# Context sums in units of four key tiles, and query rows placed by copies from PSUM

## What was changed

Query rows: a matmul with the plain query weights (`wqc_s`, in the unit `k`) gives the queries once; ScalarE rounds them to a head (`q_heads`, 128 columns in place of 512), and a second set of matmuls (`q_spread`, constant signs) adds the head with its signs to the rows of the full queries in the same PSUM bank. ScalarE (`q_place`) and, for the first two chunks, VectorE (`q_place_v`) copy the finished rows from PSUM straight to `qop`; no transfer is left for them. The keys' first transfers wait for the head alone. Filler matmuls write another bank, and 20 warm-up matmuls run in place of 8. `later_params` grows by 638 columns. Context sums: a unit covers two pairs of key tiles, and there are four buffers of exponentials in place of three. The scheduler's estimates follow.

```diff
-WARM_UP = 8
+WARM_UP = 20
...
+PLACED_BY_ACT = (2, 2, 4, 4)
+PLACED = [(sum(PLACED_BY_ACT[:c + 1]), HG * (c + 1) - sum(PLACED_BY_ACT[:c + 1])) for c in range(NC)]
...
+SUMS = [(m, m + 1) for m in range(0, len(PAIRS), 2)]
+LAST_SUM = [max(n for n, (m, _) in enumerate(SUMS) if PAIRS[m][0] == c) for c in range(NCTX)]
...
-NB = 3
+NB = 4
...
-        pe("q", c, 0.85, ("turned1", c), *if_(c, ("q_rests", c - 1)))
-        pe("k", c, 0.43, ("turned1", c), ("q", c), *if_(c, ("k_rests", c - 1)))
-        pe("v", c, 0.43, ("turned1", c), ("k", c), *if_(c, ("v_out", c - 1)))
-        act("q_heads", c, 0.7, ("q", c), *if_(c, ("q_rows", c - 1)))
-        act("k_heads", c, 0.27, ("k", c))
+        pe("q", c, 0.9, ("turned1", c), *if_(c, ("q_place", c - 1)), *if_(0 < c <= 2, ("q_place_v", c - 1)))
+        pe("q_spread", c, 0.4, ("q_heads", c), ("q", c))
+        pe("k", c, 0.68, ("turned1", c), *if_(c, ("k_rests", c - 1), ("q_heads", c - 1)))
+        pe("v", c, 0.45, ("turned1", c), ("k", c), ("q", c), ("v_out", c - 1) if c else ("values_out", NC - 1))
+        if c == 0:
+            act("signs", c, 0.5, ("values_out", 0))
+        act("q_heads", c, 0.22, ("k", c), *if_(c, ("q_spread", c - 1)))
+        act("q_place", c, 0.5 * PLACED_BY_ACT[c], ("q_spread", c), ("signs", 0), ("zero_queries", 0), ("zero_queries", 1))
+        if PLACED_BY_ACT[c] < HG:
+            dve("q_place_v", c, 0.6 * (HG - PLACED_BY_ACT[c]), ("q_spread", c), ("zero_queries", 0), ("zero_queries", 1))
+        act("k_heads", c, 0.3, ("k", c))
         act("v_out", c, 0.27, ("v", c), )
-        dve("q_rests", c, 0.62, ("q_heads", c), *if_(c, ("q_rows", c - 1)))
...
-LATER_COLS = W + BLOCK + NG * P + 4 * D + EXPERTS + 4
+LATER_COLS = W + BLOCK + NG * P + 4 * D + EXPERTS + 2 + D + NG * P
...
-        kparts = sb("kparts", [P, 3, SEQ])
-        qparts = sb("qparts", [P, NG, WQ])
+        kparts = sb("kparts", [P, 2, SEQ])
+        signs_s = sb("signs_s", [P, NG * P])
...
+        def head_rows(c, i):
+
+            rows = slice(ROWS * i, ROWS * (i + 1))
+            return qop[rows, :, i, c * WQ:(c + 1) * WQ].bitcast(F32R), bQ[rows, :].rearrange("p (g q) -> p g q", g=NG)
...
-                    sp.wait_ge(sem("k_rests"), c + 1)
+                    sp.wait_ge(sem("k_heads"), c + 1)
                     for r, part in enumerate(KEY_PARTS):
+                        if part:
+                            sp.wait_ge(sem("k_rests"), c + 1)
                         sp.dma_start(kop[r::4, :, keys], kparts[:, part, keys]).then_inc(k_rows_in[c], 16)
...
-                def q_rests(c):
-
-                    dve.wait_ge(sem("q_heads"), c + 1)
-                    if c:
-                        dve.wait_ge(q_rows_in[c - 1], HG * 16)
-                    v.scalar_tensor_tensor(qparts[:, :, :].bitcast(F32R), bQ.rearrange("p (g q) -> p g q", g=NG), is_rest,
-                                           qhead, ALU.mult, ALU.subtract).then_inc(sem("q_rests"), 1)
+                def q_place_v(c):
+                    dve.wait_ge(sem("q_spread"), c + 1)
+                    if c == 0:
+                        for n in range(2):
+                            dve.wait_ge(sem(f"zero_queries{n}"), 1)
+                    for i in range(PLACED_BY_ACT[c], HG):
+                        v.tensor_copy(*head_rows(c, i)).then_inc(sem("q_place_v"), 1)
...
-                def q_rows(c):
+                def signs(_):
+                    act.wait_ge(sem("later_params_loaded"), 16)
+                    a.copy(signs_s[:, :].bitcast(F32R), signs_f).then_inc(sem("signs"), 1)
+
+                def q_place(c):
+                    act.wait_ge(sem("q_spread"), c + 1)
                     if c % 2 == 0:
                         for n in (c, c + 1):
                             act.wait_ge(sem(f"zero_queries{n}"), 1)
-                    act.wait_ge(sem("q_rests"), c + 1)
-                    for i in range(HG):
-                        rows = slice(ROWS * i, ROWS * (i + 1))
-                        a.dma_start(qop[rows, :, i % SHARE, c * WQ:(c + 1) * WQ], qparts[rows, :, :])\
-                            .then_inc(q_rows_in[c], 16)
+                    for i in range(PLACED_BY_ACT[c]):
+                        a.copy(*head_rows(c, i)).then_inc(sem("q_place"), 1)
 
                 def turned(c):
...
-                    act.wait_ge(sem("q"), c + 1)
+                    act.wait_ge(sem("k"), c + 1)
                     if c:
-                        act.wait_ge(sem("q_rests"), c)
-                    a.activation(qhead.bitcast(F32R), bQ.rearrange("p (g q) -> p g q", g=NG), ACT.Copy,
-                                 scale=head_sign).then_inc(sem("q_heads"), 1)
+                        act.wait_ge(sem("q_spread"), c)
+                    a.copy(qhead.bitcast(F32R), bK[:, W:W + WQ]).then_inc(sem("q_heads"), 1)
...
-                        act.wait_ge(sem("context"), m - NB + 1)
+                        act.wait_ge(sem("context"), (m - NB) // 2 + 1)
...
-                    values_before, count = n
-                    if values_before:
-                        pe.wait_ge(sem("v_out"), values_before)
+                    keys_before, count = n
+                    if keys_before:
+                        pe.wait_ge(sem("k_rests"), keys_before)
+                        pe.wait_ge(sem("q_heads"), keys_before)
                     for _ in range(count):
-                        t_.matmul(ps[:, 7, 0:FILLER], still[:, :],
+                        t_.matmul(bK[:, 0:FILLER], still[:, :],
                                   still[:, :].unsqueeze(1).to_broadcast([P, FILLER // P, P]), start=True, stop=True)
 
                 def turn(c):
...
+                def q_placed(c):
+                    by_act, by_dve = PLACED[c]
+                    pe.wait_ge(sem("q_place"), by_act)
+                    pe.wait_ge(sem("q_place_v"), by_dve)
+
+                def own_queries(c):
+                    return hT[c % 2].rearrange("p (t b q) -> p t b q", t=CH, b=2)[:, :, 0, :]
+
                 def q_unit(c):
                     if c == 0:
                         pe.wait_ge(sem("later_params_loaded"), 16)
                     pe.wait_ge(sem("turned1"), c + 1)
                     if c:
-                        pe.wait_ge(sem("q_rests"), c)
-                    mine = hT[c % 2].rearrange("p (t b q) -> p t b q", t=CH, b=2)[:, :, 0, :]
+                        q_placed(c - 1)
                     for g in range(NG):
-                        last = t_.matmul(bQ[:, g * WQ:(g + 1) * WQ], wq_s[:, g * P:(g + 1) * P], mine, start=True, stop=True)
+                        last = t_.matmul(bQ[:, g * WQ:(g + 1) * WQ], wq_s[:, g * P:(g + 1) * P], own_queries(c),
+                                         start=g == 0, stop=False)
                     last.then_inc(sem("q"), 1)
 
+                def q_spread(c):
+                    if c == 0:
+                        pe.wait_ge(sem("signs"), 1)
+                    pe.wait_ge(sem("q_heads"), c + 1)
+                    for g in range(NG):
+                        last = t_.matmul(bQ[:, g * WQ:(g + 1) * WQ], signs_s[:, g * P:(g + 1) * P].bitcast(F32R),
+                                         qhead.bitcast(F32R), start=False, stop=g == NG - 1)
+                    last.then_inc(sem("q_spread"), 1)
+
                 def k_unit(c):
+
+                    if c == 0:
+                        pe.wait_ge(sem("later_params_loaded"), 16)
                     pe.wait_ge(sem("turned1"), c + 1)
                     if c:
                         pe.wait_ge(sem("k_rests"), c)
-                    t_.matmul(bK[:, 0:W], wk_s, hT[c % 2], start=True, stop=True).then_inc(sem("k"), 1)
+                        pe.wait_ge(sem("q_heads"), c)
+                    t_.matmul(bK[:, 0:W], wk_s, hT[c % 2], start=True, stop=True)
+                    t_.matmul(bK[:, W:W + WQ], wqc_s, own_queries(c), start=True, stop=True).then_inc(sem("k"), 1)
 
...
-                        pe.wait_ge(q_rows_in[t], HG * 16)
+                        q_placed(t)
...
-                def context(m):
-                    c, j = PAIRS[m]
+                def context(n):
+                    c, j = PAIRS[SUMS[n][0]]
                     g = CONTEXTS[c][0]
-                    if m == 0:
+                    if n == 0:
                         pe.wait_ge(sem("k_rests"), NC)
+                        pe.wait_ge(sem("q_heads"), NC)
                         pe.wait_ge(sem("v_out"), NC)
                         pe.wait_ge(sem("ones"), 1)
                     if j == 0 and c:
                         pe.wait_ge(sem("context_out"), c)
-                    pe.wait_ge(sem("exponential"), LAST_EXP[m] + 1)
-                    at = 0
-                    for jj in (j, j + 1):
-                        first, w = tile_of(c, jj)
-                        for i in range(HG):
-                            last = t_.matmul(pvb[32 * i:32 * i + HD + 1, first:HALF], vop[:, jj, g * HG + i, :],
```

(88 more changed lines are left out.)

12 lines of the change are left out of this document (6 added, 6 removed).

## The program it belongs to

```python
def attn(x, Wq, bq, Wk, bk, Wv, bv, Wo, bo):            # 16 heads of 8
    q, k = (exp(-square((x @ W + b).reshape(b_, s, 16, 8)) / 2) for W, b in ((Wq, bq), (Wk, bk)))
    v = (x @ Wv + bv).reshape(b_, s, 16, 8)
    return (sum(q * k, -1, keepdims=True) * v).reshape(b_, s, 128) @ Wo + bo

def ffn(x, ...):
    h = layernorm(x, ln1_scale, ln1_shift)
    q, k, v = (x @ w).reshape(b, t, 16, 8) ...           # from h
    scores = where(mask, -inf, einsum('bqhd,bkhd->bhqk', q, k))
    x = x + (einsum('bhqk,bkhd->bqhd', softmax(scores / sqrt(8)), v)) @ wo + bo
    h = layernorm(x, ln2_scale, ln2_shift)
    topk_probs = softmax(top_k(h @ gate_w, 2))           # 8 experts
    out = sum over experts e of weight_e * ((silu(h @ w1_e) * (h @ w2_e)) @ w3_e)
    return x + out

x = x + attn(layernorm(x));  x = x + ffn(layernorm(x))   # x: (4, 1024, 128) f32
```

## The kernel as it stood

| what | value |
|---|---|
| time, median of 3 | 167.57 us (167.45 to 167.81) |
| profiled execution: its own time, span of its slowest core (4) | 167.18 us, 165.4 us |
| spans of the 8 cores | 161.9 to 165.4 us |
| TensorE, VectorE, ScalarE, GpSimd busy | 90%, 69%, 56%, 30% |
| chain that ended last: TensorE, VectorE, waits in ScalarE's queue for issues (line 951) | 71%, 11%, 5% |
| TensorE busy, 8 to 50 us | 35.0 of 42 us, 11 us or so of it with line 1102 (filler) in flight |
| TensorE busy, 50 to 142 us | 89.4 of 92 us |
| VectorE busy, 50 to 110 us | 53.2 of 60 us |
| granted clock, 8 to 13 us | 0.50 |

### Its profile

How to read it: one execution, slowest core, us unless ns; L and a number is a source line. 1 busy time by engine, 2 the same in 40 slices (tenths; PEclk the granted TensorE clock), 3 DMA queues, 4 the chain that set the end, 5 groups by cost and what they waited for, 6 DMA issues and landing times.

```text
span 165.4 us, 3575 instructions; the slowest of 8 cores (161.9 to 165.4 us)
## 1 busy us (share of the span) xinstructions
PE 148.3 (90%) x1168; PEld 107.4 (65%) x1168; DVE 114.8 (69%) x426; ACT 92.9 (56%) x214; POOL 49.4 (30%) x81
## 2 busy tenths in 40 slices
PE   7299996699849999999999999999999998889993
PEld 2178785577426565555555666666677797789992
DVE  6664670969949997789999986984221459865663
ACT  6734572414729865653767576795786667233320
POOL 7681110116999980000010021110321345300000
PEclk9957999779999999999999999999999999999998
DMA  4667965131530002200000000000000000010001
GB/s 96 132 274 228 261 273 159 67 97 38 186 97 13 8 8 68 71 0 8 6 0 10 0 4 8 0 2 12 0 4 0 2 4 0 7 29 0 2 0 32
DMA packets 7538, 9.11 MB, mean 55 GB/s; under 512 B 864, under 2 KB 6752, under 8 KB 7136
## 3 DMA queue, kind: packets, MB, share of 16 engines
q1 hardware_dynamic: 5072, 7.51, 14.5%
q10 hardware_dynamic: 2448, 1.38, 3.1%
HBM read 4.70 MB, written 0.26 MB: 30 GB/s over the span
## 4 chain that ended last, share of the span: by engine, by line
PE 71%; DVE 11%; ACTq 5%; issue 4%; ACT 4%; DMA 3%; DVEq 0%
PE ps L1322 13%; PE ps L1200 12%; PE ps L1260 11%; PE ps L1235 11%; PE ps L1344 9%; ACTq L951 5%; DMA xs<-x 3%; PE ps L1102 3%; PE ps L1242 2%; PE ps L1160 2%; DVE unread L767 2%; PE ps L1220 1%; DVE bn L663 1%; PE ps L1120 1%; PE ps L1111 1%
## 5 line engine op out<-in xcount | busy, mean ns | idle before, releaser
L1037 ACT ACTIVATE probs<-ps 128x512 f32<-128x512 f32 (+1 forms) x80 | 42.2, 555 | 16.2 <-PE ps L1242 9.6
L767 DVE CUSTOM_DVE_ANT_0 unread<-ps,hidden_s 128x512 bf16<-128x512 f32 (+1 forms) x64 | 37.2, 614 | 4.3 <-PE ps L1200 4.1
L1200 PE MATMUL ps<-kop,qop 128*128 128x512 f32 (+1 forms) x96 | 37.6, 430 | 1.2 <-DVE rowmax L767 1.0
L1235 PE MATMUL ps<-qop,kop 128*128 128x512 f32 (+1 forms) x80 | 30.9, 415 | 0.2 <-ACT probs L1037 0.2
L642 POOL TENSOR_TENSOR w_s<-shared 128x256 f32<-128x256 f32 x16 | 11.6, 731 | 38.0 <-DVE shared L895 25.7
L1200 PEld LDWEIGHTS ps<-kop,qop 128*128 128x128 f32 x96 | 17.6, 195 | 8.1 <-DVE rowmax L767 4.1
L767 DVE CUSTOM_DVE_ANT_0 unread<-ps,hidden_s,first_max 128x256 bf16<-128x256 f32 (+1 forms) x32 | 18.7, 606 | 3.4 <-PE ps L1200 3.2
L1260 PE MATMUL ps<-probs,vop 128*9 128x256 f32 (+3 forms) x384 | 20.1, 327 | 0.2 <-ACT probs L1037 0.2
L1322 PE MATMUL ps<-h_head,w_head 128*128 128x256 f32 x64 | 19.6, 306 | 0.6 <-DVE w_s L902 0.6
L1235 PEld LDWEIGHTS ps<-qop,kop 128*128 128x128 f32 x80 | 14.9, 190 | 5.0 <-ACT probs L1037 2.6
L1344 PE MATMUL ps<-w_s 128*128 128x128 f32 x128 | 17.3, 278 | 0.8 <-DVE shared L915 0.8
(11 more groups left out here) (130 smaller groups left out, 240.0 us busy)
## 6 DMA issues: line engine op xcount, KB each, us to landing
w_s<-w SPq DMA_DIRECT2D x3, 1024.0 KB, 10.4
kop<-kparts SPq DMA_DIRECT2D x12, 128.0 KB, 2.1
qop<-qparts ACTq DMA_DIRECT2D x16, 64.0 KB, 2.4
hidden_s<-later_params SPq DMA_DIRECT2D x1, 678.0 KB, 5.4
xs<-x SPq DMA_DIRECT2D x4, 128.0 KB, 4.6
kop<-kparts SPq DMA_DIRECT2D x1, 512.0 KB, 6.3
mix_s<-mix_params ACTq DMA_DIRECT2D x1, 323.5 KB, 4.8
qop<-maxrows SPq DMA_DIRECT2D x8, 32.0 KB
```

Source lines behind the costliest of these rows:

```text
L767: v.tensor_tensor_reduce(out=unread[n % 2][:, 0:end - at], in0=max_b[n % MAX_BANKS][:, 0:end - at], in1=hidden[:, SEQ - W * (t + 1) + at:S ...
L1037: a.activation(probs_of(m)[:, i:i + n, at:at + w], exp_b[e % EXP_BANKS][:, 0:n * w].rearrange("p (i q) -> p i q", i=n), ACT.Exp, scale=SCALE)\
L1200: t_.matmul(max_b[n % MAX_BANKS][:, 0:end - at], queries_of(g, i, slice(t * P, (t + 1) * P)), keys_of(g, i, slice(at, end)), start=True, s ...
L1235: last = t_.matmul(to, kop[:, g, (j + s) * P:(j + s + 1) * P].bitcast(F32R), qop[:, g, i:i + n, h * HALF + first:(h + 1) * HALF].bitcast(F ...
```

## Forecast, written ahead of the run

A chain through all engines bounds the kernel until about 50 us, then TensorE to 142 us, VectorE close behind up to 110. Terms 4 + 1 + 1.5 = 6.5 us gave 161.1 us; predicted 161.3, range 158.0 to 165.5.

## On the chip

Run time went down by 4.1%.

| | before | after |
|---|---|---|
| time, median | 167.69 us (167.45 to 167.96) | 160.92 us (160.23 to 160.97, and one of 176.75) |
| after to before | | 0.9585, 95% interval 0.9555 to 0.9614 |
| spans of the cores in the profiled execution | 161.9 to 165.4 us | 155.9 to 159.2 us |
| first `exponents` matmul, median of the 8 cores | 50.5 us | 43.1 us |
| from it to the end, median of the 8 cores | 113.3 us | 113.85 us |

The change takes off 6.8 us, by the ratio 4.2%. In some executions the cores of one die show a lower granted clock and all take longer, as in the one of 176.75 us (0.81 to 0.85 on four cores), and ratios go by the others. The last two rows, from each core's first matmul of that line and its span, say where: the stage up to the first `exponents` is 7.4 us shorter, and everything behind it is half a microsecond longer.

A forecast was written before the change was run, and what follows sets the result against it.

The forecast's parts named there:

- The term for the query rows: First stage, ScalarE's queue: copies replace query transfers, whose line holds some 9 us of the chain; 4 us won.
- The term for the warm-up: Kernel start: longer warm-up closes most of TensorE's 3.23 us idle before its first transposition, then at 1.2 GHz; 1 us.
- The term for the sums: Second stage, TensorE: merging 24 context units into 12 spares some 0.2 us a seam, 2.4 us; 1.5 us counted.
- The way to the other side: Four-tile units await late exponentials from copy-loaded ScalarE: 12 stalls of 0.5 us, first stage wins 4; about 169.5 us; slower 0.08.

## Afterwards

### Why the prediction was right, and which of its steps were not

**Time and side.** The forecast was 161.3 us in a range of 158.0 to 165.5, faster; measured were 160.92 us against 167.69 us. The main cause is the placing of the query rows by copies from PSUM, without transfers. With it and the warm-up, but the sums in the old units of two key tiles, the kernel took 159.84 us, 0.954 of before. With it and the longer sums, but the old warm-up, it took 0.9584. The sums alone gave 1.005, the warm-up alone 0.9938. What came with the placing, the keys' first transfers that wait for the head alone and the matmuls that nobody reads in another bank, was not tried apart from it.

**The term for the query rows, 4 us, was too small.** The forecast read that ScalarE stood 3.99 us in its queue for the first chunk's four transfers and that some 9 us of the chain lay in such waits (5% of 165.4 us is 8.3 us), and counted 4 us of them as won. Measured, the placement brings about 7 us: the first `exponents` matmul moved from 50.5 to 43.1 us (medians over the cores), at most half a microsecond of it by the warm-up, as the kernel before with the longer warm-up alone shows (50.0 us). The mechanism was right but only a part. With the same sixteen transfers merely issued from SyncE's queue the kernel took 164.62 us against 167.36 us, and its first exponents came at 46.9 us: 3.6 us of the first stage are ScalarE's freed queue (the time moved less, since on the slowest core, 163.4 us, the granted clock fell once late). The other 3.8 us, warm-up included, come with the transfers being gone. In that run TensorE waited 1.82 us for the rows of maxima, which were issued 1.3 us after they were ready because query transfers stood ahead of them. The landing of the transfers, 2.4 us in the median before, and the wait for the single tile that they are sent from (`qparts`) go too; how those two share the remainder was not tried. The forecast has no term for the clock of the later chunks: before, it fell to 0.50 near 30 us on seven cores and again between 46 and 53 us on four, and in the changed kernel it did not fall there. That is in the 7 us, and its share is open. ScalarE's price came out a little under the forecast: 0.6 us a copy, not 0.69.

**The term for the warm-up, 1 us, was right for the clock and left out a cost.** The forecast was that 20 warm-up matmuls close the idle 3.23 us ahead of the first transposition, so that it runs at 2.4 and not at 1.2 GHz. That is what the traces show: 0.41 us for the first pair in place of 0.69 us, with the granted clock at 1.00 where it was 0.50 from 8 to 13 us. The page "TensorE: Matmul & The Clock Gate" of the Trainium skill says, under "What's actually happening", that TensorE's clock is held back by default and that activity releases it; the fall after the idle stretch and the full rate without it agree. From the first transposition to the first exponents that won 0.8 us in the kernel before (42.9 and 42.1 us) and 0.9 us in the changed one (36.0 us with 8 matmuls, 35.1 us with 20). But with 20 matmuls the transposition itself stood 0.3 to 0.4 us later: on two of eight cores it waited for warm-up matmuls still to run, which the forecast left out, and on most others its input came later, whose cause is open. So the first exponents moved by 0.5 and 0.3 us. In time the warm-up alone won 1.0 us (0.9938); taken back from the changed kernel it gave 160.49 us, no loss, but a third of a microsecond is less than these intervals tell apart.

**The term for the sums, 1.5 us, failed.** A seam is where a unit of context sums meets other work; units of four key tiles have half as many. The forecast took 0.2 us for each of the 12 spared, and read it from the matmul behind a unit, which starts its successor 0.22 us later, where later ones follow at 0.12 us. That row does not show the seam: the same matmul behind the experts' `down` matmuls, with no sums near, takes 0.20 us too. The seam is at the unit's two ends. Its last matmul starts the next work 0.11 us later than the same matmul in mid-unit, and the matmul ahead of a unit starts it some 0.1 us late. The page "TensorEngine Tiling (Array Packing)" of the Trainium skill lists under "Key Properties" that a change of tiling mode drains TensorE; the gap at each change of form agrees with it, though no run here separates that from other causes. So 0.2 us was near the mark by another reading. What failed is that the saving would stay: the stretch from the first exponents to the end is 0.4 us longer with the longer units, in both kernels (113.4 to 113.8 us in the changed one, on undisturbed cores). The 1.1 us that the context matmuls gave up came back as 1.2 us in exponents and 0.8 to 0.9 us in scores, and with the beginnings of the units counted some 2.8 us came back, by estimate. On cores whose clock did not fall, the weight loads of scores waited 2.4 us and not 1.3 for VectorE's maxima, while ScalarE waited for exponents hardly longer (15.9 and 15.6 us). The forecast named VectorE as near its limit and took off 0.9 us for it; the wait for it is where growth shows. That these waits, and not the new order of TensorE's units, are the cause is argued. It is not a matter of the last unit: split in two, with the others left at four tiles, the kernel took 160.8 us.

**The way to the other side** was that a longer unit waits for all its exponentials, 12 stalls of 0.5 us, and that the copies overload ScalarE. Some 2.8 us of the 6 came, by the estimate above, and less was saved than came back, but not by that wait: context's weight loads waited for exponentials 0.5 us and not 1.5. The second did not happen: ScalarE is busy 97.2 us and not 92.9, and its share of the chain that ended last is 4% as before.

**The sum.** 4 + 1 + 1.5 gave 6.5 us; by the runs it is some 7 us for the placement, at most half a microsecond more for the warm-up, and minus half a microsecond or so for the sums. That the total came out right is luck in part: one term was too small by 3 us and the two others too large by 2 to 3 us together.

### What to carry to other kernels

A compute engine that also issues transfers pays with its own time, and what waits behind the issue can be anything in its order: look in the timeline for idle time put down to issue, and price the whole chain that hangs on it, not the issue alone. A copy of 0.6 us on the same engine beat an issue of the same rows plus its landing, since it needs no second queue either. Fewer, longer units on the bounding engine saved some 0.2 us a seam here and lost more than that in waits elsewhere; before counting such a gain, ask whom the engine waits for. Take the price of a seam from starts at both ends of a unit, against the same matmul in mid-unit and against another change of work: busy time counts overlapped latency (2.2 us less for 1.1 us), and a slow step behind a unit can belong to the work that follows. And judge a term of a microsecond by the stage that it acts on, core by core: the time of the slowest core also holds falls of the clock that have nothing to do with it.

### What the runs showed of the hardware

Four transfers of 64 KB each held ScalarE's queue for 2.56 to 3.99 us in the kernel before, and SyncE's for 2.61 to 3.33 us when they were moved there (slowest core of each): 0.6 to 1.0 us an issue in the mean of four, on either engine.

In the kernel after, the granted clock of two of the eight cores (3 and 5) fell once, late, behind the short waits ahead of the second half's experts. Core 3 (slowest) and core 2, stretches of 2 us:

```profile
132.00:134.00 2.00, 1.32 (x10) 1.08 (x10) 1.76 (x6) 1.42 (x3) 1.16 (x2) 1.00 0.00 0
134.00:136.00 2.00, 1.93 (x11) 1.96 (x12) 1.86 (x11) 0.00 (x0) 0.04 (x1) 0.66 0.00 0
136.00:138.00 2.00, 2.00 (x12) 2.00 (x11) 1.03 (x5) 0.22 (x1) 0.66 (x1) 0.50 0.10 30
```

```profile
130.00:132.00 2.00, 1.35 (x10) 1.12 (x10) 1.76 (x6) 1.47 (x3) 1.20 (x2) 1.00 0.00 0
132.00:134.00 2.00, 1.89 (x16) 1.92 (x17) 1.90 (x12) 0.00 (x0) 0.00 (x0) 1.00 0.00 0
134.00:136.00 2.00, 2.00 (x20) 2.00 (x19) 1.83 (x12) 0.98 (x3) 0.70 (x1) 1.00 0.22 66
```

Both cores had TensorE busy 1.3 of 2 us just before, and one fell to 1.2 GHz and the other did not. It costs about 1.4 us: 115.2 and 115.3 us from the first exponents to the end on the cores where it fell, 113.8 to 113.9 us on five of the others. (Core 4 has 115.1 us for another reason: its last output transfers were issued at 155.01 us and its span ends at 158.7 us, 3.7 us later; on core 0 it is 2.4 us.) As the time is that of the slowest core, such a fall on any core counts. In the profiled execution with the last unit split no core had it.
